# A graph-attention and expert kernel: blocks of 125 nodes in order of size, with the output projection and the experts interleaved into the two aggregations

**Profiler page.** One profiled execution on the slowest core, in us unless ns is written; L12 is line 12 of the kernel. 1 busy time (PEld: TensorE's weight loads), 2 busy tenths in 40 slices (PEclk: granted clock), 3 DMA queues, 4 the chain that ended last, 5 costly groups with the idle time before them and its releaser, 6 DMA issues. The chain is left out here.

```text
span 7038.9 us, 106684 instructions
## 1 busy us (share of the span) xinstructions
PE 5847.7 (83%) x21834; PEld 2984.3 (42%) x21834; DVE 4269.2 (61%) x13779; ACT 2797.7 (40%) x6729; POOL 3370.4 (48%) x3421
## 2 busy tenths in 40 slices
PE   5577888877999999999995588888888888779999
PEld 3222222233333333333333445554455445456666
DVE  4578999977777777777777633333333333344443
ACT  2002777743555545445443233333333333332332
POOL 0000000006777777777773477777777777610000
PEclk8657999998999999999996766667766776689999
DMA  2100000006888888888881154554444444500000
GB/s 86 39 0 0 0 0 0 0 0 203 240 239 240 240 240 240 239 241 240 240 229 31 40 152 132 134 133 133 133 134 133 134 134 132 110 16 10 21 10 11
DMA packets 309658, 825.53 MB, mean 117 GB/s; under 512 B 68514, under 2 KB 86024, under 8 KB 309288
## 3 DMA queue, kind: packets, MB, share of 16 engines
q0 software_dynamic: 216480, 677.55, 34.3%
q1 hardware_dynamic: 92808, 143.52, 6.7%
HBM read 794.49 MB, written 26.33 MB: 117 GB/s over the span
## 5 line engine op out<-in xcount | busy, mean ns | idle before, releaser
L1107 PE MATMUL heads_banks<-heads_rows,heads_hot 128*128 128x512 f32 x3328 | 1782.0, 644 | 141.1 <-DVE heads_rows L994 139.8
L948 POOL DMA_INDIRECT heads_rows<-table,shared_node_of x1664 | 1575.7, 947 | 546.3 <-issue 473.3
L948 POOL DMA_INDIRECT out_rows<-table,shared_node_of x1664 | 1579.8, 949 | 533.2 <-issue 454.5
L1107 PE MATMUL out_banks<-out_rows,out_hot 128*128 128x256 f32 x3328 | 1573.5, 599 | 306.4 <-DVE out_hot L998 303.7
L1064 ACT ACTIVATE sums<-heads_banks x1664 | 993.5, 597 | 1052.9 <-PE heads_banks L1107 1052.9
L1064 ACT ACTIVATE late_sums<-out_banks x1664 | 637.3, 383 | 1417.4 <-PE out_banks L1107 1417.4
L994 DVE TENSOR_TENSOR heads_rows<-heads_rows,heads_ps_k 128x512 f32<-128x512 f32 x1664 | 1128.5, 679 | 0.1
L1107 PEld LDWEIGHTS out_banks<-out_rows,out_hot 128*128 128x128 f32 x3328 | 732.9, 272 | 523.6 <-issue 460.9
L983 DVE TENSOR_TENSOR out_score<-out_score,out_rows 128x4 f32<-128x4 f32 x416 | 69.3, 167 | 987.1 <-DMA out_rows<-table,shared_node_of 987.1
L842 PE MATMUL sort_ps_a<-sort_by_tile,sort_by_lane 125*128 125x365 f16 x1650 | 538.1, 328 | 149.1 <-ACT sort_by_lane L744 86.0
L1107 PEld LDWEIGHTS heads_banks<-heads_rows,heads_hot 128*128 128x128 f32 x3328 | 502.1, 190 | 366.2 <-issue 318.9
(11 more groups left out here) (320 smaller groups left out, 7159.2 us busy)
## 6 DMA issues: line engine op xcount, KB each, us to landing
heads_lanes<-lane_rows SPq DMA_DIRECT2D x208, 256.0 KB, 4.8
out_lanes<-lane_rows SPq DMA_DIRECT2D x208, 256.0 KB, 3.5
heads_rows<-table,shared_node_of POOLq DMA_INDIRECT x1664, 3.8
out_rows<-table,shared_node_of POOLq DMA_INDIRECT x1664
table<-proj_rows SPq DMA_DIRECT2D x48, 260.0 KB, 2.0
table<-mid_rows SPq DMA_DIRECT2D x48, 130.0 KB, 2.0
proj_x_raw<-in_x POOLq DMA_DIRECT2D x6, 896.0 KB, 5.6
moe_x_raw<-in_x POOLq DMA_DIRECT2D x7, 768.0 KB, 5.3
```

The source lines that it names most:

```text
L948: nc.gpsimd.indirect_dma_start(out=rows[:, g % RING, j, :], out_offset=None, in_=table[:, :], in_offset=bass.IndirectOffsetOnAxis(ap=node_ ...
L1107: nc.tensor.matmul(banks[:, bass.ds(info[j], width)], hot[:, g % HOTS, j, :], rows[:, g % RING, j, 0:width], start=False, stop=True, skip_ ...
```

**Starting point.**

| | us |
|---|---|
| median of three runs | 7042.14 |
| the profiled execution, its own time | 7040.51 |
| its span in the trace | 7038.9 |
| PE, DVE, ACT, POOL busy | 5847.7, 4269.2, 2797.7, 3370.4 |

**Reference program.**

```python
def gat(x, src, dst, W, b, a, g, beta):            # one head, or the output layer
    h = x @ W.T + b
    score = (h @ a[:d])[src] + (h @ a[d:])[dst]
    e = exp(-leaky_relu(score, 0.2))
    s = segment_sum(e[:, None] * h[dst], src, num_segments=6250)
    return layernorm(s, eps=1e-5) * g + beta        # the heads: elu of it
# 8 heads of 64 columns on layernorm(x), joined to 512 columns; then one output layer 512 -> 256
x = x + elu(gat(elu(heads(layernorm(x))), src, dst, W_out, ...))
t = layernorm(x)
p = softmax(t @ router_w.T); the two largest, rescaled to sum 1 -> combine[node, 8]
y = t
for e in range(8):
    y = y + combine[:, e:e+1] * (gelu(t @ w1[e] + b1[e]) @ w2[e] + b2[e])
out = x + y
```

**Change tried.** A block is 125 nodes, so there are 50 equal blocks, and they are ranked by their number of tiles, fewest first; `first_row` keeps the first node of each rank. The rank thus bounds the step at which a block's sum is done (`done_by`). `project_out` and `experts` become generators that yield the step from which their next piece may be issued, and `Beside.upto(step)` puts those pieces into each engine's program between the aggregation's own instructions: the projection of a block is issued 3 to 25 steps after it in the first aggregation, and the experts, two blocks at a time and one expert each 8 steps, in the second. GpSimd has no part in either now; the standard deviation is made from Ln, Exp and a Newton step rather than Sqrt, and the norms by bn_stats. Two experts' Gelu are done in a row, and the Exp table is loaded again behind them. The score bank `ps_s` has one buffer where it had two. In the sort, the masks for the ranks are not made a second time, and the loops over blocks are unrolled. Of the diff, the sort's and the set-up's smaller edits are left out.

```diff
-BLOCKS = -(-NODES // P)
-LAST = NODES - (BLOCKS - 1) * P
-CHUNK_BLOCKS = 7
+NB = max(n for n in range(1, P + 1) if NODES % n == 0)
+BLOCKS = NODES // NB
+CHUNK_BLOCKS = 10
 CHUNKS = BLOCKS // CHUNK_BLOCKS
-assert CHUNKS * CHUNK_BLOCKS == BLOCKS
+assert CHUNKS * CHUNK_BLOCKS == BLOCKS and CHUNK_BLOCKS % 2 == 0 and BLOCKS % 2 == 0 and BLOCKS <= 64
...
+MOST_TILES = (EDGES + P * BLOCKS - 1) // P
+STEPS = -(-MOST_TILES // P) * P
...
+EXP_SET = "natural_log_exp_and_others"
...
+                for b in range(BLOCKS):
+                    nc.vector.tensor_scalar(member[:, b * PCOLS:(b + 1) * PCOLS], key[:, cols], k["iota"][0:EP, b:b + 1], None,
+                                            ALU.is_equal).then_inc(s["is_member"], 1)
...
-                def mask_of(b, slot):
-                    which = k["iota"][0:EP, b:b + 1] if isinstance(b, int) else k["iota"][0:EP, bass.ds(b, 1)]
-                    nc.vector.tensor_scalar(mask[:, slot, :], key[:, cols], which, None, ALU.is_equal).then_inc(s["masked"], 1)
...
+                for b in range(BLOCKS):
+                    turn = b + part * BLOCKS
+                    dve.wait_ge(s["ranked"], turn + 1)
+                    dve.wait_ge(s["rank_used"], turn + RANKS)
+                    nc.vector.copy_predicated(place[:, part, :], member[:, b * PCOLS:(b + 1) * PCOLS].bitcast(U16),
+                                              ps_r[b % RANKS][0:EP, 0:PCOLS]).then_inc(s["rank_used"], 1)
...
+            seq.mark(nc.vector.scalar_tensor_tensor(size_key[:, :], tiles_all[:, :], float(P), k["iota_p"][:, :], ALU.mult, ALU.add))
...
+            nc.vector.tensor_scalar(is_before[:, :], ps_a[:, 1, 0:P], size_key[:, :], None, ALU.is_gt).then_inc(s["is_compared"], 1)
...
+            nc.vector.tensor_scalar(first_row[:, :], ps_a[0:1, 1, 0:BLOCKS], float(NB), None, ALU.mult)
...
+            nc.tensor.matmul(ps_a[:, 0, 0:2], is_before[:, :], tiles_and_one[:, :], start=True, stop=True).then_inc(s["prefixed"], 1)
...
+class Beside:
+    def __init__(self, *works):
+        self.works = [w for w in works if w is not None]
+        self.due = [next(w, None) for w in self.works]
+    def upto(self, step):
+        while True:
+            ready = [(d, n) for n, d in enumerate(self.due) if d is not None and (step is None or d <= step)]
+            if not ready:
+                return
+            n = min(ready)[1]
+            self.due[n] = next(self.works[n], None)
+def done_by(rank):
+    return STEPS if rank == BLOCKS - 1 else MOST_TILES * (rank + 1) // BLOCKS
...
-        ps_s = st.ps("ps_s", [P, 2, 512])
+        ps_s = st.ps("ps_s", [P, 512])
...
+        works = beside(ctx, s["taken"], loaded, len(loads))
...
+            extra = Beside(*(work() for work in works["vector"]))
...
+                extra.upto(g * GROUP)
...
+                extra.upto(g * GROUP + 1)
...
+                extra.upto(g * GROUP + 3)
+            extra.upto(None)
...
+            extra = Beside(*(work() for work in works["scalar"]))
+            act.preload_act_table_set(EXP_SET)
...
+                    extra.upto(step)
+            extra.upto(None)
...
-                if g >= 2:
-                    pe.wait_ge(s["reduced"], base["reduced"] + g - 1)
+                if g >= 1:
+                    pe.wait_ge(s["reduced"], base["reduced"] + g)
...
+                    extra.upto(step)
+            extra.upto(None)
...
+def project_out(nc, ctx, sems, k, taken, sums1, g_heads, beta_heads, w_out, b_out, a_out, first_row, table2, s_src2):
...
+    def vector():
...
+        for rank in range(BLOCKS):
+            done = done_by(rank)
+            yield done + 3
+            dve.wait_ge(taken, done)
+            for h in range(HEADS):
+                seq.mark(dve.bn_stats(stats[:, h, :], sums1[0:NB, rank * HD + h * HDIM:rank * HD + (h + 1) * HDIM]))
+            seq.wait()
+            yield done + 4
+            seq.mark(dve.tensor_tensor(mean[:, :], stats[:, :, 1], stats[:, :, 4], ALU.add))
+            seq.mark(dve.tensor_tensor(apart[:, :], stats[:, :, 1], stats[:, :, 4], ALU.subtract))
+            seq.mark(dve.tensor_tensor(within[:, :], stats[:, :, 2], stats[:, :, 5], ALU.add))
+            seq.wait()
+            seq.mark(dve.tensor_tensor(apart[:, :], apart[:, :], apart[:, :], ALU.mult))
+            seq.mark(dve.tensor_scalar(mean[:, :], mean[:, :], 0.5, None, ALU.mult))
+            seq.wait()
+            dve.scalar_tensor_tensor(within[:, :], apart[:, :], HDIM / 4.0, within[:, :], ALU.mult, ALU.add)\
+                .then_inc(s["var_ready"], 1)
+            yield done + 7
+            dve.wait_ge(s["is_root"], rank + 1)
+            dve.wait_ge(s["var_ready"], rank + 1)
+            seq.mark(dve.tensor_tensor(newton[:, :], root[:, :], root[:, :], ALU.mult))
+            seq.wait()
+            seq.mark(dve.scalar_tensor_tensor(newton[:, :], within[:, :], HDIM * LN_EPS, newton[:, :], ALU.add, ALU.mult))
+            seq.wait()
+            seq.mark(dve.tensor_scalar(newton[:, :], newton[:, :], -0.5 / HDIM, 1.5, ALU.mult, ALU.add))
+            seq.wait()
+            if rank:
+                dve.wait_ge(s["is_normed"], 2 * rank)
+            seq.mark(dve.tensor_tensor(scale[:, :], root[:, :], newton[:, :], ALU.mult))
+            seq.wait()
+            dve.scalar_tensor_tensor(bias[:, :], mean[:, :], -1.0, scale[:, :], ALU.mult, ALU.mult).then_inc(s["scaled"], 1)
+            yield done + 17
+            dve.wait_ge(s["is_power"], rank + 1)
+            dve.scalar_tensor_tensor(powers, powers, 1.0, by_q, ALU.min, ALU.add).then_inc(s["is_elu"], 1)
+            yield done + 24
+            dve.wait_ge(s["products"], rank + 1)
+            if rank:
+                dve.wait_ge(s["stored"], 16 * rank)
+            dve.tensor_tensor(rows[0:NB, 0:FEAT + 1], ps_h[0:NB, 0:FEAT + 1], b_row[0:NB, 0:FEAT + 1], ALU.add)
+            dve.tensor_tensor(s_src2[0:NB, rank:rank + 1], ps_h[0:NB, FEAT + 1:OUT], b_row[0:NB, FEAT + 1:OUT], ALU.add)\
+                .then_inc(s["rows_made"], 1)
...
+    def scalar():
...
+        for rank in range(BLOCKS):
+            done = done_by(rank)
+            yield done + 5
+            act.wait_ge(s["var_ready"], rank + 1)
+            if rank:
+                act.wait_ge(s["scaled"], rank)
+            seq.mark(act.activation(root[:, :], within[:, :], ACT.Ln, bias=k["eps"][0:NB, :], scale=1.0 / HDIM))
+            seq.wait()
+            act.activation(root[:, :], root[:, :], ACT.Exp, scale=-0.5).then_inc(s["is_root"], 1)
+            for part in range(2):
+                yield done + 9 + part
+                act.wait_ge(s["scaled"], rank + 1)
+                if rank:
+                    act.wait_ge(s["turned"], rank)
+                for h in range(part * HEADS // 2, (part + 1) * HEADS // 2):
+                    ins = act.activation(normed[:, h * HDIM:(h + 1) * HDIM], sums1[0:NB, rank * HD + h * HDIM:rank * HD + (h + 1) * HDIM],
+                                         ACT.Identity, bias=bias[:, h:h + 1], scale=scale[:, h:h + 1])
+                ins.then_inc(s["is_normed"], 1)
             for q in range(KQ):
+                yield done + 13 + q
+                act.wait_ge(s["turned"], rank + 1)
+                if rank:
+                    act.wait_ge(s["products"], rank)
+                act.activation(powers[:, q, :], by_q[:, q, :], ACT.Exp, bias=beta_col[:, q:q + 1], scale=g_col[:, q:q + 1])
+                ins = act.activation(by_q[:, q, :], by_q[:, q, :], ACT.Relu, bias=beta_col[:, q:q + 1], scale=g_col[:, q:q + 1])
+            ins.then_inc(s["is_power"], 1)
...
+    def tensor():
...
+        for rank in range(BLOCKS):
+            done = done_by(rank)
+            yield done + 11
...
+                ins = pe.transpose(by_q[:, q, :], normed[:, q * P:(q + 1) * P], k["ident"][0:NB, 0:NB])
+            ins.then_inc(s["turned"], 1)
...
+                yield done + 19 + q
...
+                ins = pe.matmul(ps_h[0:NB, 0:OUT], powers[:, q, :], w_t[:, q, :], start=q == 0, stop=q == KQ - 1)
+            ins.then_inc(s["products"], 1)
...
+def experts(nc, ctx, sems, k, taken, loaded, weights_loaded, sums2, x, g_out, beta_out, router_w, w1_sb, b1, w2_sb, b2, first_row, out):
...
+    def hidden_at(number):
+        return done_by(2 * (number // EXPERTS) + 1) + 24 + 8 * (number % EXPERTS)
+    def sums_at(number):
+        return hidden_at(number + 2) + 4 if number + 2 <= LAST_EXPERT else hidden_at(number) + 8
...
+    def front_vector():
...
+        for rank in range(BLOCKS):
+            done, pair, half = done_by(rank), rank // 2, rank % 2
+            given_h, first_h = given[:, half, :], first[:, half, :]
+            yield done + 3
+            dve.wait_ge(taken, STEPS + done)
+            seq.mark(dve.bn_stats(stats[:, :], sums2[0:NB, rank * FEAT:(rank + 1) * FEAT]))
+            seq.wait()
+            dve.bn_aggr(spread_1[:, :], stats[:, :]).then_inc(s["var_1"], 1)
+            yield done + 7
...
+            if half == 0:
+                continue
```

(111 more changed lines are left out.)

1063 lines of the change are left out of this document (439 added, 624 removed).

**Predicted.** The prediction took GpSimd's gather issue, 2034 us per aggregation, as the pace, and asked how far each aggregation stretches. Start, first aggregation, tail, second aggregation and tail: 1540 + 2270 + 40 + 2400 + 70 = 6320 us, range 6080 to 6620.

**Effect.** Run time went down by 9.6%.

The changed kernel takes 6370.55 us, the median of eight runs (6352.85 to 6377.28), against 7042.35 us of the kernel before: a ratio of 0.9043, with a 95% interval of 0.9033 to 0.9053. The forecast was 6320 us, between 6080 and 6620.

The account below looks back on a forecast made before the run.

Parts of the forecast that it names:

- The gathers as the pace: Both aggregations: GpSimd's 1579.8 us busy plus 454.5 us issue time make 2034 us for 1664 steps, whatever other engines do.
- First aggregation, 2270 us forecast: First aggregation with the output projection beside it: stretches from 2160 to 2270 us, with waits in fixed program order.
- nearly full: First aggregation: TensorE busy 1961 of 2160 us gets the projection's 152, VectorE's 1648 gets about 240; both hardly fit.
- Second aggregation, 2400 us forecast: Second aggregation with the experts beside it: stretches from 2130 to 2400 us.
- 2200 us of TensorE work: Second aggregation: about 1240 us at full clock plus the experts' 740 make 1980, or 2200 at a clock of 0.9.
- ScalarE's stretches of about 4 us: Second aggregation: 100 pairs of table loads, 257 us, each hold up bank copies about 4 us, partly becoming TensorE waiting.
- The clock: Second aggregation: a denser TensorE gets a higher clock, about 0.9 instead of 0.69.
- The sort, 20 us forecast: Sort before the first aggregation: loses its second masks but is bound by other chains, so 20 us less.
- forecast of 1540 us: Sort and projection ahead of the first aggregation: 1560 us before, less 20 us, make 1540 us.
- Tails, 40 and 70 us forecast: Behind the aggregations: 40 us for the first's last block and next stage's start, 70 us for the second's last blocks.
- The way to the other side: Whole kernel: clock stays 0.69, 4 us unhidden per ScalarE stretch, first aggregation 2470 us; about 7340 us. Chance of slower: 0.04.

**Why the prediction was right.**

**The main cause** of the outcome is that two stretches in which GpSimd issued no gathers were filled. 332 us between the aggregations became 38 us, and 895 us behind them became 60 us, and the aggregations that took the work in grew by 203 and 315 us. That the interleaving does this and nothing else in the change is shown by the run with every piece issued behind its aggregation: 7591 us, slower even than the kernel before, with the aggregations back at 2095 and 2099 us. The kernel gained because the 1664 gathers of an aggregation take about 2092 us when nothing holds them up, and TensorE, VectorE and ScalarE had room beside them.

**The gathers as the pace.** The forecast took GpSimd's busy and issue time, 2034 us of 1664 steps, as the floor of each aggregation. The two aggregations of before took 2091.5 and 2091.9 us, though one has twice the columns for TensorE and twice the work for VectorE, and with the table loads taken out the second one took 2120 us with all of the experts in it. This step was right; the floor is 58 us higher than the forecast put it, which counted only 455 of the 533 us that GpSimd was idle before its gathers.

**First aggregation, 2270 us forecast; 2294 us measured** from first to last copy. The total was close, but partly by luck, and the reasoning on the stretch was only half right. I read the stage's length as 2160 us by cutting it at 1560 us, where the sort still had some 70 us to go; the true length was 2092, so the stretch was 203 us and not 110. And I named TensorE and VectorE as nearly full. They were not the limit: with the projection's pieces from the transposes on issued 2 to 6 steps later, the same instructions took 2127 us. So 167 of the 203 us came from waits in fixed program order, with an engine standing at a piece of the projection whose input was not ready while the aggregation's own work lay behind it. VectorE stood 44 times in 2000 us at the elu, 3.7 us each time, and TensorE 44 times at the transposes, 1.7 us each.

**Second aggregation, 2400 us forecast, 2407 us measured.** The forecast had two terms, 2200 us of TensorE work and some 200 us for ScalarE's stretches of about 4 us around each pair of table loads. The first was too large: TensorE was busy for 2071 us. (Its working also has a slip: 1758 us at 0.69 of the clock are 1213 us at full speed, not 1240, which makes the term 2170 us.) The other was too small, and the runs put the stretch of 315 us mostly on it. With Relu for Gelu and no table loads, the aggregation took 2120 us, 287 us less; with the experts' products in bfloat16, which halved the experts' TensorE time, it still took 2299 us and TensorE still waited 284 us for ScalarE. So the total came out right because the two errors cancelled.

The loads cost 200 x 1.283 = 257 us on ScalarE, which is busy for only 1128 of 2407 us. They cost TensorE more than that, in two ways. First, every aggregation step needs a bank copy from ScalarE, there are three banks, and the code lets TensorE have at most two sums that are not copied yet. Two loads with four Gelu between them hold ScalarE for 4.1 us (the first of these stretches runs from 4020.9 to 4025.0 us). TensorE has used up its two sums about 1 us after the stretch begins, does what else lies ahead of its next step, and stands: 95 waits of 2.6 us on the mean, 243 us in all. Second, TensorE's clock falls behind the wait: over the 100 stretches the mean is 0.99 before them, 0.58 from 2 to 4 us after them, and 0.99 again from 11 us after. Without the loads the stage's clock was 0.95, not 0.88, and the aggregation's own matmuls took 1181 instead of 1280 us. How the 287 us divide between the two ways was not measured.

The Trainium skill, page "ScalarE: Activation LUTs", section "Table sets: the hidden batching unit", asks for calls to be batched by table set rather than by function. This case agrees: the loads are 1283 ns each in the trace, and 287 us of the second aggregation went with them. The batching here was two experts per change of table, with the loads on an engine whose copies pace the main chain.

**The clock.** The granted clock is a mean, as a share of 2.4 GHz, so a value between 0.5 and 1 means that a stage was partly at 1.2 and partly at 2.4 GHz. The forecast was that a denser TensorE gets a higher clock, about 0.9. It is 0.88 in the second aggregation, from 0.69 before; 0.70 again with the experts issued behind it. The step was right. What mostly holds it at 0.88 are the table loads, which the forecast did not connect with the clock: without them it is 0.95. The step also has a reverse side that the forecast did not name: work taken away from TensorE lowers the clock for the work that is left. With the bfloat16 products it is 0.78, and the aggregation's own matmuls took 1463 us instead of 1280.

The Trainium skill, page "TensorE: Matmul & The Clock Gate", section "What's actually happening", says that the throttled state is the default and that activity releases it. The trace agrees at the stretches just named: the clock is the lower one after TensorE has stood, and the higher one again after it has worked for a while.

**The sort, 20 us forecast, 72 us measured.** This term was mis-sized, and the reasoning behind it was wrong. I put the gain on the second masks and took the rest as bound by other chains. Making the masks twice again moved the start of the first aggregation by 9 us. That the forecast of 1540 us for all that lies ahead of the first aggregation still met the measured 1557 us is luck: 1540 was taken from 1560 us, where the stage of before ended only at 1629 us. What the traces show on the path is the rolled loop of TensorE's counting matmuls. VectorE waited 12.5 us for it in each of six rounds, 74.8 us in all, and with the loop unrolled it no longer waits. That the unrolling does this is read from the traces and from the masks having been ruled out; it is not shown by a run, since the loop itself was not rolled back.

**Tails, 40 and 70 us forecast, 38 and 60 us measured.** The terms are right.

**The way to the other side,** a clock that stays at 0.69, every ScalarE stretch unhidden and a first aggregation of 2470 us, did not occur. Its part on ScalarE did, to 2.6 of the 4 us each time, and without the table loads the clock was 0.95.

What stays open: how the 287 us of the table loads divide between waiting and the lower clock, and how the 28 us that are left in the second aggregation without table loads and the 35 us in the first with later pieces divide between TensorE's volume and remaining waits.

**What to carry to other kernels.**

When an engine that issues gathers paces two long stages and is idle between and behind them, move the block-wise work of the neighbours beside the gathers: here 1227 us of it cost 98 us of tails and 518 us of stretch. After that, look at each engine's waits for the inserted pieces. A piece issued before its input is ready holds up all that lies behind it, and moving pieces later by 2 to 6 steps gave 177 us without changing an instruction. Count also what the inserted work costs on the engine that frees buffers: here its uninterrupted stretches of 4.1 us, against a main chain that could run ahead by two steps, mattered more than its busy share of 47%. Then look at the clock behind each such stretch, since the wait is not the whole price.

**What the runs showed of the hardware that I had not expected.**

- A wait of some 2.6 us on TensorE, repeated 95 times, cost clock as well: in the 2 to 4 us after a pair of table loads the granted clock was 0.58 on the mean of 100, where it was 0.99 before them.
- Fewer products on TensorE slowed the ones that stayed: with the experts' products in bfloat16 the granted clock of the stage fell from 0.88 to 0.78, and an unchanged group of 3328 matmul instructions went from 472 to 535 ns each.
- A rolled loop of matmuls can lag behind the engine that feeds it though its matmuls are short. In the sort, VectorE had made its 49 masks and stood for 12.5 us until the 49 counting matmuls on them were through; with both loops unrolled, VectorE's and TensorE's, this wait was 0.4 us in the round from 325.6 us on.
- VectorE made 85 us of extra masks beside 139 us of predicated copies, and the sort ended only 9 us later. Without the masks one copy followed the other in 0.57 us, though it takes 0.47 us, since each waits in the program for the one before it; with a mask between two copies they followed in 0.60 us. TensorE was not what they waited for: VectorE's copies waited for it 6 us in all in the changed kernel.
